# Unread TensorE products in the conditioning network of a fused attention and expert kernel

**Trace summary.** How to read it: one execution, slowest core, us unless ns; L and a number is a source line. 1 busy time by engine, 2 the same in 40 slices (tenths; PEclk the granted TensorE clock), 3 DMA queues, 4 the chain that set the end, 5 groups by cost and what they waited for, 6 DMA issues and landing times.

```text
span 399.7 us, 6159 instructions
## 1 busy us (share of the span) xinstructions
PE 367.8 (92%) x2192; PEld 323.2 (81%) x2192; DVE 279.2 (70%) x487; ACT 148.0 (37%) x277; POOL 166.7 (42%) x148
## 2 busy tenths in 40 slices
PE   3989699897998999999999999999989994899996
PEld 2688588786887998889898989899878983598795
DVE  2858696894768848894789758894689746664443
ACT  4636593531326322551345232532153302431200
POOL 4468988792536306550556025620254112500000
PEclk9999989998999999999999999999999999599999
DMA  8837104010250113210340033011331024003101
GB/s 278 315 75 279 27 2 158 6 22 2 105 161 6 22 63 114 85 26 0 105 157 20 7 105 105 2 24 57 102 105 28 1 80 131 0 0 94 65 2 52
DMA packets 22642, 29.87 MB, mean 75 GB/s; under 512 B 2400, under 2 KB 12768, under 8 KB 22624
## 3 DMA queue, kind: packets, MB, share of 16 engines
q1 hardware_dynamic: 21872, 28.18, 22.4%
q10 hardware_dynamic: 752, 1.45, 1.1%
HBM read 19.13 MB, written 8.39 MB: 69 GB/s over the span
## 4 chain that ended last, share of the span: by engine, by line
PE 43%; issue 11%; POOL 10%; DVE 9%; ACT 4%; POOLq 0%; DVEq 0%
PE rows L400 8%; PE rows L401 8%; PE rows L402 8%; PE feat L400 4%; PE feat L401 4%; PE feat L402 4%; POOL soft L990 4%; POOL probsT L936 3%; POOL vdiag L977 2%; DVE ssum L1218 2%; DVE soft L1231 2%; PE score L400 1%; PE score L401 1%; PE score L402 1%; DVE y L1264 1%
## 5 line engine op out<-in xcount | busy, mean ns | idle before, releaser
L977 POOL TENSOR_TENSOR vdiag<-tmp,keep 128x1024 fp32r<-128x1024 f32 x8 | 15.8, 1970 | 90.8 <-PE aux L402 90.7
L990 POOL TENSOR_TENSOR soft<-soft,smx 128x512 f32<-128x512 f32 x32 | 33.4, 1052 | 41.3 <-DVE smx L1213 41.3
L756 ACT ACTIVATE soft<-soft 128x512 f32<-128x512 f32 x32 | 20.0, 626 | 73.1 <-POOL soft L990 73.0
L1001 POOL TENSOR_TENSOR soft<-soft,srec 128x512 f32<-128x512 f32 x32 | 33.6, 1051 | 31.8 <-DVE srec L1220 31.8
L400 PE MATMUL feat<-y,wd 128*128 128x256 f32 x128 | 36.7, 287 | 0.1
L400 PE MATMUL feat<-c,wq 128*128 128x256 f32 x128 | 36.6, 286 | 0.0
L401 PE MATMUL feat<-y,wd 128*128 128x256 f32 x128 | 36.2, 283 | 0.0
L402 PE MATMUL feat<-y,wd 128*128 128x256 f32 x128 | 36.2, 283 | 0.0
L402 PE MATMUL feat<-c,wq 128*128 128x256 f32 x128 | 36.2, 283 | 0.0
L401 PE MATMUL feat<-c,wq 128*128 128x256 f32 x128 | 36.1, 282 | 0.0
L713 ACT ACTIVATE probsT<-soft 128x512 fp32r<-128x512 f32 x32 | 20.0, 632 | 38.0 <-DVE soft L1231 38.0
(11 more groups left out here) (222 smaller groups left out, 1127.9 us busy)
## 6 DMA issues: line engine op xcount, KB each, us to landing
xin<-swap SPq DMA_DIRECT2D x16, 256.0 KB, 2.9
x<-in_x SPq DMA_DIRECT2D x14, 256.0 KB, 2.7
swap<-x SPq DMA_DIRECT2D x14, 256.0 KB, 2.3
out<-x SPq DMA_DIRECT2D x14, 256.0 KB, 2.0
staging<-in_x SPq DMA_DIRECT2D x6, 512.0 KB, 4.1
kdiag<-kv_hl SPq DMA_DIRECT2D x60, 32.0 KB, 2.0
wq_raw<-in_wq SPq DMA_DIRECT2D x2, 512.0 KB, 8.6
wo_raw<-in_wo SPq DMA_DIRECT2D x2, 512.0 KB, 10.8
```

Source lines behind the costliest of these rows:

```text
L756: act.activation(soft[:, p, :], soft[:, p, :], ACT.Exp).then_inc(s_exp, 1)
L977: pool.tensor_tensor(vdiag[:, 0:2 * GB * 4 * HD].rearrange("p (n c d) -> p n c d", c=4, d=HD), vnat.rearrange("p (n e) -> p n e", e=2 * HD ...
L990: pool.tensor_tensor(s, s, smx[:, p, :].unsqueeze(2).to_broadcast((P, 2 * HC, SEQ)), ALU.subtract).then_inc(s_sub, 1)
L1001: pool.tensor_tensor(s, s, srec[:, p, :].unsqueeze(2).to_broadcast((P, 2 * HC, SEQ)), ALU.mult).then_inc(s_norm, 1)
```

**Starting point.**

| what | value |
|---|---|
| median of 3 runs | 398.67 us (397.85 to 399.51) |
| the profiled execution's own time | 401.53 us |
| its span | 399.7 us |
| mean granted clock of TensorE | 0.979 |
| TensorE busy | 367.8 us (92%) |
| VectorE busy | 279.2 us (70%) |
| GpSimd busy | 166.7 us (42%) |
| ScalarE busy | 148.0 us (37%) |
| TensorE busy from 4 to 8 us, 8 to 12 us, 12 to 16 us | 2.38, 3.22, 3.72 us |
| TensorE busy from 16 to 20 us, 20 to 24 us | 3.69, 3.67 us |

**Reference program.**

```python
h = gelu(cond @ W0 + b0)
h = gelu(h @ W1 + b1)
att = softmax(h @ W2 + b2)                        # 64 x 8
agg_w = einsum('bk,koi->boi', att, weight)        # a 32x32 mixing per sequence
c1 = einsum('boi,bih->boh', agg_w, x) + (att @ bias_k)[:, :, None]
x = x + attention(c1, Wq, Wkv, Wo)                # 32 heads of 16, causal, alibi bias
y = conv1d(x, conv_w, groups=4) + (cond @ c_weight.T)[:, :, None] + fside
x = x + y @ W_org.T + experts(y, lora_down, lora_up, softmax of keys)
```

**Patch.** Twenty-one unread products are in front of the first mixing instead of three: three behind the first layer, three behind the second, seven behind the context product, two behind the product with `sel`, and six instead of three behind these. The fifteen of `warm_early` take as operands what the first load brought, so they wait for no other load. Each is 128x128 by 128x256 in f32, and writes the same idle bank.

```diff
--- before.py
+++ after.py
@@ -408,19 +408,28 @@
                     pe.matmul(row[1][:, 0:GT], ones, kp("alibi"), start=True, stop=True)
 
 
+            def warm_early(n):
+
+                for _ in range(n):
+                    pe.matmul(row[1][:, 0:GT], st("w0"), start[:, 0:GT], start=True, stop=True)
+
             pe.wait_ge(mlp_in, 16)
             pe.matmul(small[:, 0:BATCH], st("w0"), st("condT"), start=True, stop=True).then_inc(mlp_mm, 1)
+            warm_early(3)
             pe.wait_ge(mlp_act, 1)
             pe.matmul(small[:, 0:BATCH], st("w1"), hmlp[:, 0, :], start=True, stop=True).then_inc(mlp_mm, 1)
+            warm_early(3)
             pe.wait_ge(mlp_act, 2)
             pe.matmul(small[0:BATCH, 0:MIX], hmlp[:, 1, :], st("w2"), start=True, stop=True).then_inc(mlp_mm, 1)
             pe.wait_ge(rest_in, 16)
             pe.matmul(sc[0][:, 0:BATCH], st("cwT"), st("condT"), start=True, stop=True).then_inc(ctx_mm, 1)
+            warm_early(7)
             pe.wait_ge(mixs_dve, 7)
             pe.matmul(small[:, 0:NB4 * MIX], st("sel")[0:BATCH, :], diag_att[0:BATCH, :],
                       start=True, stop=True).then_inc(mlp_mm, 1)
+            warm_early(2)
             pe.wait_ge(keep_in, 16)
-            warm(3)
+            warm(6)
 
             def experts():
                 for t in range(PH):
```

**Effect.** Run time went up by 0.8%.

The changed kernel took 402.81 us (median of 10 runs, 400.32 to 403.92) against 398.67 us for the kernel before (10 runs, 397.46 to 402.42). The ratio is 1.008, with a 95% interval of 1.0045 to 1.0115, so it is slower by 3.2 us (1.8 to 4.6); the means are 3.2 us apart (402.18 and 398.97), the medians 4.1. Three of the seventeen executions of the kernel before that were timed beside experiments 5 and 6 (402.56 to 404.36 us, over 1.5% above the fastest) count as slow, and the ratios there leave them out.

A forecast was written before the change was run, and what follows sets the result against it. TensorE's serial chain at the start was taken to bound: first mixing 3.5 us late, less 0.8 us given back, net +2.7 to +3 us reaching the end; predicted 401.5 us, slower, range 399.5 to 404.0.

The forecast's parts named there:

- Three products behind the first layer push the second to about 7.0 us: Start of TensorE's chain: three unread products from 4.45 us at the slow level end at about 7.0, delaying the second layer.
- The clock rises at 8 to 9 us and the third layer stands at 9.0: Second group of three: unbroken work raises the clock, so they end near 9.0 us; the third layer stood at 6.21.
- its worse case: TensorE's clock rises only at 11 us, making the net change +4.5 us.
- Seven more products behind the third layer take 3.3 us: Ahead of the selection product: seven unread products at 0.43 us each end at about 12.3 us.
- The selection product waits for the seven products, not for VectorE: TensorE's seven products end at about 12.3 us, VectorE is ready at about 11.6; the selection product comes 3.5 us later.
- The eight products behind it just fit VectorE's work: Between selection product and first mixing: eight unread products, 3.4 us, fit into VectorE's 3.6 us; mixing starts at about 16 us.
- The fast clock gives 0.8 us back, from transposes and unread products: Between mixing and key products: 0.8 us credited; the rest of the stretch is not TensorE's, the bias waits for GpSimd.
- The lateness reaches the end: Later stages hang on the delayed results, so the net +2.7 to +3 us reaches the end of the kernel.
- The strongest way to another end: Rival: later waits absorb the delay and the fast clock pays for the rest, 398.0 us; no separate chance given.

The follow-up runs named there:

- experiments 5 and 6: 5: the changed kernel again, on another chip, ratio 1.0102; 6: the kernel before plus three unread ScalarE copies ahead of the second GELU, ratio 1.0039.

**Why the prediction held.**

The main cause of the measured outcome is that the unread products stand in a serial chain and are longer than the waits they fill. They made the mixing weights ready 4.9 us later (17.30 us instead of 12.37) and the first mixing 5.3 us later (17.80 instead of 12.48). A faster clock gave 1.1 us back, and the key and value products started 3.7 us late. The kernel got slower by 3.2 us (1.8 to 4.6). The forecast was 401.5 us, slower, within 399.5 to 404.0; measured were 402.81 us. Point by point:

- **Three products behind the first layer push the second to about 7.0 us: right.** It came at 7.18. A product took 0.85 us at the 1.2 GHz level and the wait was 0.41 us.
- **The clock rises at 8 to 9 us and the third layer stands at 9.0: mis-sized.** The clock rose at about 10.5 us, so all three products of the second group ran at the slow level and the third layer stood at 10.31. This term makes 1.3 us of the 1.8 us between the measured lateness (5.3) and the forecast one (3.5). The prediction named a later rise, at 11 us, as its worse case, with +4.5 us.
- **Seven more products behind the third layer take 3.3 us: somewhat low.** The selection product came 3.7 us behind the third layer; the context product, which stands between them (0.43 us), was left out of the sum.
- **The selection product waits for the seven products, not for VectorE: right.** VectorE was done at 12.48 us, TensorE at 14.02.
- **The eight products behind it just fit VectorE's work: nearly.** The weights were ready at 17.30 us and the first mixing began at 17.80. The overrun of 0.5 us cost nothing further on, because the bias, the next step, waits for two splits on GpSimd that start from the weights (17.45 to 20.16 us). The prediction had seen that wait.
- **The fast clock gives 0.8 us back, from transposes and unread products: slightly low against one trace, too high against the other.** From the bias to the key and value products the kernel took 3.78 us instead of 4.87, so 1.1 us came back. In a second trace of the kernel before, the clock rose 4 us earlier by itself and that stretch took 3.78 us too: against that execution the change gave nothing back, and the key and value products are 4.7 us late.
- **The lateness reaches the end: the direction is shown, the size is not.** With no product added and a pause in its place that put the first mixing just as late, the kernel was 8.1 us slower (6.3 to 9.8). With a pause of 2.0 us it was 1.6 us slower (0.1 to 3.0), hardly clear of none. The strongest way to another end, that later waits absorb the delay altogether, is refuted by the longer pause.
- **The work itself: no cost found, for four of the products.** Put in front of the first load's landing, where TensorE is idle, they changed the time by 0.6 us (-0.4 to +1.6). For the others no run separates their work from the delay they cause.

The forecast's sum was 2.7 to 3 us and the key and value products came 3.7 us late, so the sum was 0.7 to 1 us low at that point. That the end of the kernel, 3.2 us, lies still nearer to the forecast is partly luck, as the table of all variants shows. Lateness is in one trace each, against the first trace of the kernel before; the cost is from repeated executions.

| variant | first mixing late | key and value products late | cost |
|---|---|---|---|
| pause in the chain, no product added | 5.3 us | 4.0 us | 8.1 us (6.3 to 9.8) |
| the change, eighteen products added | 5.3 us | 3.7 us | 3.2 us (1.8 to 4.6) |
| the same, on another occasion | 5.2 us | 3.5 us | 4.1 us (1.8 to 6.4) |
| only the six behind the first two layers | 3.3 us | 3.3 us | 6.3 us (4.3 to 8.4) |
| only the other twelve | 3.3 us | 1.6 us | 3.9 us (2.8 to 4.9) |
| pause of 2.0 us | 2.0 us | 0.7 us | 1.6 us (0.1 to 3.0) |
| four products ahead of the first load | -0.6 us | -1.7 us | 0.6 us (-0.4 to +1.6) |
| the kernel before, second trace | 0.0 us | -1.1 us | - |

The costs rise with the lateness, but not one for one, and the change itself costs less than its neighbours in the table.

Which part of the change is to blame? Both halves cost by themselves. Taking away half of the delay did not help at the key and value products: with the six alone TensorE waited 1.52 us for the softmax, its clock fell again (granted 0.50 from 14 to 22 us) and the stretch from the bias on took 5.07 us instead of 3.78. What was saved in lateness was lost in clock, and the products came 3.3 us late instead of 3.7. That the six alone cost more at the end than all eighteen is not certain (4.3 to 8.4 against 1.8 to 4.6 and 1.8 to 6.4), and nothing in the traces explains it.

Two differences between the first two traces are not the change's. VectorE's two probability splits near 50 us took 2.73 us before and 4.27 us after, but 4.26 us in a second trace of the kernel before. And the key and value products moved by 1.07 us between two executions of the kernel before. Measured from the first layer, these two traces of one kernel differ by -1.1 us at the key and value products, +0.9 to +1.5 us from 54 to 112 us and -0.7 us at the last product. So a comparison of single traces is good to about 1.5 us here, which is much of the effect; the costs, timed over several executions, carry the conclusion.

What stays open is the way from the key and value products to the end. A pause that made them 4.0 us late cost 8.1 us; the change made them 3.7 and 3.5 us late and cost 3.2 and 4.1 us. The clock ahead of them can account for no more than the 0.4 or 0.5 us between them. Behind them the traces gain and lose several us: the changed kernel, against the first trace of the kernel before, is 5.0 us late at 54 us, 3.0 us from 128 to 317 us and 2.4 us at its last product; in its second trace it is 6.0, 3.0 and 1.5 us late there. The shifts lie around stretches in which the granted clock fell, for reasons that no run isolates. From 50 to 60 us it was 0.87 and 0.73 in the two traces of the kernel before, and 0.83 and 0.55 in the two of the changed one. The profiled execution of the kernel with the pause, its fastest (402.38 us), is 1.2 us late at its last product and doesn't show where the three slower ones (404.27 to 407.36 us) lost their time.

**What to carry to other kernels.**

An engine's in-order queue makes filler work part of the chain: before putting unread products in a wait, compare their length at the clock level of that moment (here 0.85 us each) with the wait (here 0.4 us), and let no group be longer than it. Filler ahead of a load that hasn't landed cost nothing that could be told here (0.6 us, -0.4 to +1.6), but a later wait of 1.5 us in the chain can undo what it did for the clock. To test whether lateness alone costs time, insert a pause on the other engine: it separates the delay from the work that causes it. Read the pause's true length from the trace (here 3.3 us instead of 1.9, for a table load that it drew into the chain), and don't expect the end of the kernel to move by just that length. And before crediting a stage with what a faster engine gives back, find what the next step waits for: here the bias waited for GpSimd, so mixing itself gave nothing.

**What was unexpected of the hardware.**

The clock rose at about 14 us in one execution of the kernel before and at about 18 us in another, with the same instructions within 0.1 us of each other up to the selection product; the granted clock reads 1.00 throughout both stretches, and only the durations tell (0.63 against 0.39 us for a 512-column product). Once the fast level had been reached, the granted clock did record a fall: it read 0.50 where products had become slow again, from 8 to 14 us with four products ahead of the first load, and from 14 to 22 us with only the six products behind the first two layers. The Trainium skill, page "TensorE: Matmul & The Clock Gate", section "What's actually happening", says that the moment varies from run to run with where the first product lands; these traces agree that it varies, but the two moments are 4 us apart, much more than the 500 ns either way that it states.

The fast level was lost at short waits: with four products ahead of the load TensorE was fast at 4.4 us, and slow again behind a wait of 1.72 us; with the six products alone it was lost about 1 us behind one of 1.52 us.

VectorE's two splits took 2.73 us beside GpSimd's work in one execution and 4.26 us in another of the same kernel. The Trainium skill, page "SBUF — State Buffer", section "SBUF: two separate sides", describes a port pair that VectorE and GpSimd share, and that whichever starts first holds for a whole instruction. It fits that GpSimd's two splits at that time took 2.98 us in the execution where VectorE was quick, and 2.53 us in the other one of this kernel and 2.51 us in the changed kernel's, where it wasn't; no run here isolates it.
